# An attention block over short sequences: one copy of x instead of two, V projected before the attention, and the softmax chain run once per two pairs

## What was changed

Nearly the whole kernel is rewritten; what follows is its core. Only the layout `x_t` is loaded. For each pair, ScalarE scales the weights of H and of V in one instruction (`scaled_weights`), and TensorE computes H in plain fp32 in tiles of 64x32 with 224 columns and V in tiles of 64x28 with 64 columns, the V tiles between the chunks of H (`projections`). The means' share goes through 16 one-column products (`bias_products`). Energies of a pair fill four tiles of 28 rows, one per 32 partitions, 16 side by side. The mixing is two products on 448 columns per two pairs, and it picks the diagonal. The chain works on 128x448 elements once per two pairs (a unit); the shift of the softmax moved from VectorE to GpSimd. The transposed attention is used where it lies, with V as the stationary operand (`outputs`). GpSimd's `rest_of_x`, ScalarE's `to_diagonal`, `leading_x` and `z_out`, and VectorE's `rest_of_mean`, `rest_of_weights`, `own_energies` and `channel_square` are gone.

```diff
-X_SLOTS = 10
-RES_SLOTS = 3
-Z_LAG = 2
-O_LAG = Z_LAG + 1
+SIDES = 2
+UNIT = 2
+X_SLOTS = 14
+V_SLOTS = 8
+W_SLOTS = 4
+RES_SLOTS = 4
+O_LAG = 3 * UNIT
...
-        xs = sb("xs", [P, X_SLOTS, SETS, G, EMB])
-        xt = sb("xt", [P, X_SLOTS, HALVES, COLS])
+        xt = sb("xt", [P, X_SLOTS, COLS])
+        wts = sb("wts", [P, W_SLOTS, 2 * EMB])
+        vs = sb("vs", [P, V_SLOTS, N, EMB])
...
-                    load_turned(q)
-                    load_rows(q - Z_LAG)
+            for q in range(X_SLOTS):
+                load(q)
...
 # GpSimd
-            def rest_of_x(p):
...
+            def softmax_shift(u):
+                pool.wait_ge(tmax_ready, u + 1)
+                after(pool, ex_ready, u)
+                nc.gpsimd.tensor_tensor(t3[:], t2[:], tmax[:].unsqueeze(2).to_broadcast([P, NB, SEQ]),
+                                        ALU.subtract).then_inc(t3_ready, 1)
...
 # ScalarE
-            def z_out(p, j):
-            def leading_x(p):
-            def to_diagonal(p, quads):
...
+            def h_out(q):
+                k = q % B_SLOTS
+                act.wait_ge(h_mm, TILES * (q + 1))
+                act.wait_ge(h_bias_ready, q + 1)
+                after(act, e_mm, q)
+                nc.scalar.activation(ht[:], ps_h[:, :, 0:HALF], ACT.Identity, bias=h_bias[:, k:k + 1],
+                                     scale=gscale[:, k:k + 1]).then_inc(ht_ready, 1)
+            def v_out(q):
+                act.wait_ge(v_mm, TILES * (q + 1))
+                after(act, o_mm, q - V_SLOTS + 1)
+                nc.scalar.activation(vs[:, q % V_SLOTS], ps_v[:], ACT.Copy).then_inc(vs_ready, 1)
+            def scaled_weights(q):
...
+                nc.scalar.activation(wts[:, q % W_SLOTS], aw[:], ACT.Copy,
+                                     scale=gscale[:, k:k + 1]).then_inc(wts_ready, 1)
...
 # TensorE
+            def projections(q):
+                w = q % W_SLOTS
+                pe.wait_ge(wts_ready, q + 1)
+                pe.wait_ge(xt_loaded[q % X_SLOTS], fills(q))
+                after(pe, ht_ready, q)
+                after(pe, vs_ready, q)
+                CHUNK = 224
+                per = N // (COLS // CHUNK)
+                for c in range(COLS // CHUNK):
+                    j, at = c * CHUNK // HALF, c * CHUNK % HALF
+                    for d in range(0, EMB, QUAD):
+                        for b in range(SETS):
+                            lo = EMB * b + d
+                            h = nc.tensor.matmul(ps_h[lo:lo + QUAD, j, at:at + CHUNK], wts[batch(b), w, d:d + QUAD],
+                                                 columns(q, c * CHUNK, CHUNK)[batch(b)], start=True, stop=True)
+                            if c == COLS // CHUNK - 1:
+                                h.then_inc(h_mm, 1)
+                    for n in range(per * c, per * (c + 1)):
+                        for r in range(SIDES):
+                            for b in range(SETS):
+                                lo = side(b) + QUAD * r
+                                v = nc.tensor.matmul(ps_v[lo:lo + ROWS, n],
+                                                     columns(q, r * HALF + n * ROWS, ROWS)[batch(b)],
+                                                     wts[batch(b), w, EMB:2 * EMB], start=True, stop=True)
+                                if n == N - 1:
+                                    v.then_inc(v_mm, 1)
+            def bias_products(q):
+                w, k = q % W_SLOTS, q % B_SLOTS
+                pe.wait_ge(wts_ready, q + 1)
+                pe.wait_ge(gneg_ready, groups(q))
+                after(pe, o_bias_ready, q)
+                after(pe, cent_ready, (q - 1) // UNIT - (1 if (q - 1) % UNIT == 0 else 0))
...
+            def mixing(u):
+                pe.wait_ge(en_ready, UNIT * (u + 1))
+                after(pe, cent_ready, u)
+                for s in range(PAIR):
+                    m = nc.tensor.matmul(mixed, part[f"mix{s}"],
+                                         en[:, u % 2, :, :, s].rearrange("p u n k -> p (u n) k"),
+                                         start=s == 0, stop=s == PAIR - 1)
+                m.then_inc(mix_mm, 1)
+            def outputs(q):
+                pe.wait_ge(att_t_ready, q // UNIT + 1)
+                pe.wait_ge(vs_ready, q + 1)
+                after(pe, res_ready, q)
+                for n in range(N):
+                    for r in range(SIDES):
+                        for b in range(SETS):
+                            lo = side(b) + QUAD * r
+                            rows = slice(lo, lo + ROWS)
+                            o = nc.tensor.matmul(ps_o[batch(b), r, n * ROWS:(n + 1) * ROWS],
+                                                 vs[rows, q % V_SLOTS, n],
+                                                 att_t[rows, q // UNIT % 2, q % UNIT, n, 0:ROWS],
+                                                 start=True, stop=True)
+                o.then_inc(o_mm, 1)
+            def energies(q):
+                pe.wait_ge(ht_ready, q + 1)
+                after(pe, en_ready, q)
+                for n in range(N):
+                    for r in range(SIDES):
+                        for b in range(SETS):
+                            lo = side(b) + QUAD * r
+                            e = nc.tensor.matmul(ps_e[lo:lo + ROWS, n * ROWS:(n + 1) * ROWS],
+                                                 ht[batch(b), r, n * ROWS:(n + 1) * ROWS],
+                                                 columns(q, r * HALF + n * ROWS, ROWS)[batch(b)],
+                                                 start=True, stop=True)
                 e.then_inc(e_mm, 1)
...
+            for q in STEPS:
+                u = q // UNIT - 1
+                if has(q):
+                    projections(q)
+                if has(q + 1):
+                    bias_products(q + 1)
+                if q % GN_PAIRS == 0 and has(q + 2):
+                    group_means(q + 2)
+                if q % UNIT == 0 and unit(u):
+                    mixing(u)
+                if has(q - O_LAG):
+                    outputs(q - O_LAG)
+                if has(q):
+                    energies(q)
```

More of the change, by code:

```diff
@@ L35, with conv_preact_kernel @@
 LN_EPS = 1e-5
-def conv_preact_kernel(nc, x_rows, x_t, consts, mask_c, out_t, SEQ, EMB):
-    NP, _, _, SLOTS_G, _ = x_rows.shape
+def conv_preact_kernel(nc, x_t, consts, out_t, SEQ, EMB):
+    NP, _, COLS = x_t.shape
+    HALF = COLS // SIDES
     ROWS = PAIR * SEQ
[L43 to L47, removed]
+    N = HALF // ROWS
+    NB = UNIT * N
+    NU = NP // UNIT
     SCALE = float(EMB) ** -0.5
-    assert NP % GN_PAIRS == 0 and X_SLOTS % GN_PAIRS == 0
-    assert SETS * EMB == P and ROWS <= QUAD and COLS <= 512
+    assert NP % UNIT == 0 and NP % GN_PAIRS == 0 and X_SLOTS % GN_PAIRS == 0
+    assert SETS * EMB == P and ROWS <= QUAD and HALF <= 512 and N * EMB == 1024 and UNIT * N * SEQ <= 448
     with ExitStack() as ctx:
@@ L126, in conv_preact_kernel @@
-        ps_m = psum("ps_m", [P, 512])
[L127 to L133, removed]
+        gneg = sb("gneg", [P, B_SLOTS])
@@ new lines, in conv_preact_kernel @@
+        gscale = sb("gscale", [P, B_SLOTS])
+        h_bias = sb("h_bias", [P, B_SLOTS])
+        o_bias = sb("o_bias", [P, B_SLOTS])
+        en = sb("en", [P, 2, UNIT, N, PAIR, SEQ])
+        esum = sb("esum", [P, NB])
+        cent = sb("cent", [P, NB, SEQ])
+        cg = sb("cg", [P, NB, SEQ])
+        sq = sb("sq", [P, NB, SEQ])
+        ssum = sb("ssum", [P, NB])
+        lve = sb("lve", [P, NB])
+        lln = sb("lln", [P, NB])
+        lrs0 = sb("lrs0", [P, NB])
+        nw = [sb(f"nw{n}", [P, NB]) for n in range(3)]
@@ new lines, in conv_preact_kernel @@
+        lrs = sb("lrs", [P, NB])
+        t1 = sb("t1", [P, NB, SEQ])
+        t2 = sb("t2", [P, NB, SEQ])
+        tmax = sb("tmax", [P, NB])
+        t3 = sb("t3", [P, NB, SEQ])
+        ex = sb("ex", [P, NB, SEQ])
+        den = sb("den", [P, NB])
+        rden = sb("rden", [P, NB])
+        rden_s = sb("rden_s", [P, NB, PAIR])
+        att = sb("att", [P, NB, QUAD])
+        att_t = sb("att_t", [P, 2, UNIT, N, QUAD])
+        ps_h = psum("ps_h", [P, SIDES, 512])
+        ps_v = psum("ps_v", [P, N, EMB])
@@ L202, in after, with has, unit, fills @@
                 eng.wait_ge(semaphore, value)
[L204 to L216, removed]
+        def has(q):
+            return 0 <= q < NP
+        def unit(u):
+            return 0 <= u < NU
+        def fills(q, slots=X_SLOTS):
+            return (q // slots + 1) * DMA
+        def groups(q):
+            return q // GN_PAIRS + 1
+        def columns(q, at=0, n=COLS):
+            return xt[:, q % X_SLOTS, at:at + n]
+        def batch(b):
+            return slice(EMB * b, EMB * b + EMB)
+        def side(b):
+            return EMB * (SETS - 1 - b)
         STEPS = range(-STATS_LEAD, NP + O_LAG + 1)
@@ L221, in _, with load @@
         def _(sp):
[L222 to L233, removed]
-                    load_turned(q)
```

(233 more changed lines are left out.)

536 lines of the change are left out of this document (111 added, 425 removed).

## The computation

```python
def _gn(v, G=32, eps=1e-5):                       # groups of 2 embedding columns, over C and SEQ
    B_, H_, W_, C_ = v.shape
    g = v.reshape(B_, H_, W_, G, C_ // G)
    m = jnp.mean(g, axis=(1, 2, 4), keepdims=True)
    s = jnp.var(g, axis=(1, 2, 4), keepdims=True)
    return ((g - m) / jnp.sqrt(s + eps)).reshape(v.shape)

q, k, v = (jnp.einsum('bcqd,ed->bcqe', x, W) + b for W, b in ((Wq, bq), (Wk, bk), (Wv, bv)))
energy = jnp.einsum('bcqd,bckd->bcqk', q, k)
energy1 = jnp.einsum('al,bclv->bcav', w_c, energy)
energy1 = (energy1 - mu) * rsqrt(var + LN_EPS) * ln_g + ln_b      # layer norm over the last axis, 14 wide
att = softmax(energy1 / EMB ** 0.5, axis=-1)
out = jnp.einsum('bcal,bclv->bcav', att, v)
# the block: x + conv(_gn(x), ...)
```

## Where the time went without the edit

| | before |
|---|---|
| time, median of 3 runs | 589.38 us (588.99 to 590.99) |
| time of the profiled execution, span of its slowest core | 590.8 us |
| TensorE (PE) busy | 470.6 us (80%), 11080 matmuls |
| VectorE (DVE) busy | 529.7 us (90%) |
| ScalarE (ACT) busy | 476.9 us (81%) |
| GpSimd (POOL) busy | 396.2 us (67%) |
| mean granted TensorE clock, slowest core | 0.965 |
| DMA | 94.69 MB, 160 GB/s over the span |

### One profiled run, no edit

The page is one execution under the profiler, slowest core; times in us unless marked ns, Lnnn a source line. Parts: engine busy times, 40 slices in busy tenths (PEclk is TensorE's granted clock), DMA queues, the critical chain, the costliest instruction groups (busy, mean ns, idle before and its releaser), DMA issues. The chain is left out here.

```text
span 590.8 us, 27987 instructions; the slowest of 8 cores (583.1 to 590.8 us)
## 1 busy us (share of the span) xinstructions
PE 470.6 (80%) x11080; PEld 322.9 (55%) x11080; DVE 529.7 (90%) x1480; ACT 476.9 (81%) x961; POOL 396.2 (67%) x650
## 2 busy tenths in 40 slices
PE   1757698698888788888888888888887787988867
PEld 1545475465555555555555665555556555655544
DVE  4698889979999999999999999999899996999863
ACT  2568788788888888888888888888788886888873
POOL 5476747757677766776786677668667676677640
PEclk9979989989999999999999899999899997899998
DMA  8942665664454555445544544654554475531113
GB/s 232 314 166 63 169 146 157 162 185 152 161 199 150 172 176 193 140 165 199 182 147 168 197 150 160 189 171 162 165 187 148 164 187 138 171 133 65 50 50 124
DMA packets 28064, 94.69 MB, mean 160 GB/s; under 512 B 3104, under 2 KB 3232, under 8 KB 27936
## 3 DMA queue, kind: packets, MB, share of 16 engines
q1 hardware_dynamic: 27648, 92.29, 49.5%
q10 hardware_dynamic: 288, 0.62, 0.4%
HBM read 63.54 MB, written 29.36 MB: 157 GB/s over the span
## 5 line engine op out<-in xcount | busy, mean ns | idle before, releaser
L393 ACT ACTIVATE att_bd<-att_t 32x448 f32<-32x448 f32 x256 | 147.3, 575 | 46.9 <-DVE att_t L560 42.2
L291 POOL TENSOR_TENSOR att<-ex,rden_s 128x448 f32<-128x448 f32 x64 | 60.9, 952 | 114.0 <-DVE rden_s L545 114.0
L284 POOL TENSOR_TENSOR x_lo<-xt,x_hi 128x896 fp32r<-128x896 f32 x64 | 123.8, 1935 | 4.0 <-ACT x_hi L374 3.9
L763 PE MATMUL ps_z<-att_bd,xs 128*64 128x112 f32 x2048 | 118.2, 271 | 7.3 <-ACT att_bd L393 3.7
L763 PEld LDWEIGHTS ps_z<-att_bd,xs 128*64 128x64 f32 x2048 | 104.3, 143 | 31.3 <-ACT att_bd L393 27.8
L704 PEld LDWEIGHTS ps_e<-xt,ht 64*28 64x28 f32 x8192 | 75.5, 102 | 77.4 <-issue 73.6
L704 PE MATMUL ps_e<-xt,ht 64*28 64x28 f32 x8192 | 85.4, 195 | 33.6 <-issue 30.7
L345 ACT ACTIVATE ht<-ps_h,h_bias,gscale 128x448 f32<-128x448 f32 x128 | 91.6, 717 | 9.4 <-DVE h_bias L477 6.2
L353 ACT ACTIVATE znt<-ps_z,gshift,gscale 128x448 f32<-128x448 f32 x128 | 90.9, 711 | 4.3 <-PE ps_z L763 4.2
L452 DVE BATCH_NORM_STATS2 stats<-xt 128x6 f32<-128x448 f32 x128 | 79.0, 620 | 5.9 <-DMA xt<-in_x_t 5.9
L499 DVE TENSOR_TENSOR x_lo<-gneg,x_hi 128x1 fp32r<-128x1 f32 x64 | 79.7, 1246 | 1.2
(11 more groups left out here) (62 smaller groups left out, 844.3 us busy)
## 6 DMA issues: line engine op xcount, KB each, us to landing
xs<-in_x_rows SPq DMA_DIRECT2D x64, 512.0 KB, 6.7
xt<-in_x_t SPq DMA_DIRECT2D x64, 448.0 KB, 5.9
out_t<-res SPq DMA_DIRECT2D x64, 448.0 KB, 3.0
const<-in_consts ACTq DMA_DIRECT2D x1, 497.0 KB, 7.0
not_first<-in_not_first ACTq DMA_DIRECT2D x1, 112.0 KB, 9.2
```

Of the source, the lines that this page charges most:

```text
L284: nc.gpsimd.tensor_tensor(x_lo[:, p % 2, :, 0:COLS], xt[:, p % X_SLOTS], x_hi[:, p % 2, :, 0:COLS].bitcast(F32), ALU.subtract).then_inc(x_ ...
L291: nc.gpsimd.tensor_tensor(att[:, :, 0:ROWS].rearrange("p n (s k) -> p n s k", s=PAIR), ex[:].unsqueeze(2).to_broadcast([P, BG, PAIR, SEQ]) ...
L393: nc.scalar.activation(att_bd[q, :, r], att_t[q, :, 0:ROWS], ACT.Copy).then_inc(bd_ready, 1)
L763: z = nc.tensor.matmul(ps_z[j][lo:lo + Z_COLS, (g % GH) * GC:(g % GH + 1) * GC], xs[:, k, b, g, d:d + Z_COLS], att_bd[:, b * G + g].rearra ...
```

## Expected

TensorE was to bound the kernel: H, V, energies, outputs, mixing, biases and means sum to 6.0 to 7.7 us a pair; 64 steps of 6.9 plus some 45 us of filling and draining gave 486 us, range 425 to 560.

## On the chip

Change in run time: +61.1%.

| | before | after |
|---|---|---|
| time, median of 4 runs | 590.18 us (588.99 to 592.47) | 950.69 us (946.76 to 953.67) |
| ratio after / before, 95% interval | | 1.611 (1.605 to 1.617) |
| profiled execution, span of its slowest core | 590.8 us | 948.0 us |
| matmuls, each with a weight load of its own | 11,080 | 27,912 |
| VectorE, ScalarE, GpSimd busy | 529.7, 476.9, 396.2 us | 309.9, 251.0, 259.4 us |

The account below looks back on a forecast made before the run.

Parts of the forecast that it names:

- The work that the other engines lose: VectorE, ScalarE and GpSimd shed copies, remainder of x and a subtraction, falling to 5.6, 4.3 and 4.2 us a pair.
- TensorE sets the end: With the other engines relieved, TensorE's work was to bound the kernel, at 6.0 to 7.7 us a pair.
- The step that failed: TensorE's energies and outputs, 128 instructions each, priced like 128 that took 1.27 us: 2.55 us a pair together.
- The columns' price: TensorE's H at 1.75 and V at 2.0 us a pair with four tiles at once; 3.75 in turn, 2.0 overlapped.
- 45 us of filling: Filling and draining around the 64 steps, taken to stay as before: 590 less 64 times 8.5 us.
- the upper sum of 7.7: TensorE's work in us a pair, the upper end of the summed range from 6.0.
- the middle of 6.9: TensorE's step in us a pair, between 6.0 and 7.7, used for the forecast time.
- The way to slower that was named: Quarter tiles overlap only two at a time: H 3.5, V 4.0, step about 11.5 us, over 700 us; slower 0.13.

## Looking back

### Why the prediction was wrong

The main cause: TensorE ran out of instructions. They come in packets of 256, that is 128 matmuls with their weight loads, and packets came about 4 us apart (median 3.97 us). Where TensorE was through with a packet earlier, it stood still until the next came: 126 stops, 201 us in all, ended 1.1 to 1.7 us after a packet had landed. The change has 2.5 times as many matmuls, 27,912 against 11,080, so 219 packets against 89, and 950.7 us are 4.34 us for each. At the shortest distance of two packets in any trace, 3.2 us, 219 of them take 701 us, an estimate, and that is already more than the 590.2 us before. With 7 of 8 columns of H and 3 of 4 of V and of the mixing left out, and the instructions the same, the kernel still took 916.9 us. With the same columns and V in twice as many products it took 1202.6 us, and with the columns in about half as many products throughout 551.5 us.

- **The work that the other engines lose.** It was forecast that VectorE, ScalarE and GpSimd fall to 5.6, 4.3 and 4.2 us a pair. They fell a little further: 309.9, 251.0 and 259.4 us over 64 pairs are 4.8, 3.9 and 4.1. The mechanism was right, and it bought nothing, since none of the three set the end any more.
- **TensorE sets the end.** Right: TensorE and its stops are 97% of the chain after, and its waits for other engines, read-outs included, are under 30 us. But it was to be TensorE's work that sets the end, and it was its supply.
- **The step that failed** is the one that priced energies and outputs as "128 instructions each like those that took 1.27 us", and summed all of TensorE's work in that manner. The 1.27 us were one burst, with the other 45 matmuls of the pair, most of them larger, spread over the rest of the step, so that the next instructions had time to come; 128 of 173 matmuls of a pair stood in that burst, and it came once in 8.5 us. After, 436 matmuls a pair stand in one burst after another, 3.4 packets, which at 4.06 us are 13.8 us a pair, and with 64 pairs 885 us; filling and draining bring it near the 951 us measured. The sum had each instruction's price, but no term for the pace at which instructions arrive. The page before showed the sign: the largest wait of TensorE was 30.7 us of issue, with no releaser, at those same energies.
- **The columns' price** came out as forecast where it could be read. H and V were forecast at 1.75 and 2.0 us a pair, 3.75 if they run in turn; in the kernel with half as many products they took 1.8 and 2.0 us in one pair, and 4.1 us together in the pair ahead. H ran there in 64x64 tiles, so the price of its 64x32 tiles was not measured. That kernel's 551.5 us, less 45 us of filling, are 7.9 us a pair: near the upper sum of 7.7, without overlap, and not the middle of 6.9. It lies inside the forecast range (425 to 560 us), but it has half of the forecast's instructions, so this does not make the forecast of the change right.
- **The way to slower that was named**, quarter tiles that overlap only two at a time, was not the reason; that its time of over 700 us fits the measured one is luck. Where most of the columns were left out and the tiles kept, the kernel still took 916.9 us, and with half as many products V's 64x28 tiles took 2.0 us a pair, the price of four at once, not 4.0.
- **The granted clock** has no term in the sum, whose prices come from a kernel that ran at 0.965. It fell to between 0.64 and 0.67 on the eight cores' averages, and to its lower level of 1.2 GHz in many stretches that hold a stop (0.50 from 461 to 464 us and from 473 to 477 us, around stops of 2.55 and 2.11 us). It came back to 0.96 when the instructions were halved, so it went with the shortage here. How much of the 361 us it adds by itself was not isolated; if the supply takes 701 us at least, what is left for it, for work longer than the supply, and for filling and draining is about 250 us. In the kernel with few columns the clock stood at 0.50 on the slowest core, and the unshortened outputs took 3.63 us for 128.

The Trainium skill, "Runtime: NRT & Kernel Launch", section "Instruction fetch mechanics", says that each engine's instructions come in blocks of 16 KiB, 256 instructions. The trace agrees: 219 packets of 16.4 KB, and stops after about 128 matmuls with their weight loads. The page also holds that this is mostly hidden. Here it is not: TensorE stood still for over 200 of 948 us, and 64 packets more cost 252 us.

What holds the next packet back is not its transfer, 1.03 us of the 3.97. TensorE goes on 1.42 us after a packet has landed, and the next transfer starts at the earliest 0.99 us after that; the three add up to 3.4 us. What happens in the last two stays open; no run here takes them apart.

### What to carry to other kernels

Count the instructions per microsecond of the engine that is to set the end, and not only its columns: where TensorE was through with 128 matmuls and their weight loads in under about 4 us, one packet after another, the next ones were not there. The rate of a short burst in a trace is not a rate that holds; look for issue waits at that burst first: here they were the sign that it already outran its supply. Where small products can share a stationary operand or be made longer, fewer and longer ones are the lever, and a test that changes count and columns apart tells within two runs which one is paid.

### What the runs showed of the hardware that had not been expected

- Where TensorE was short of instructions, one cost its place in the supply almost whatever it did: with V's 8,192 matmuls cut from 64 to 16 columns, and H and the mixing cut as well, 34 us came back in all, but 8,192 more of 32 columns cost 252 us, 31 ns each.
- Small tiles reach about 10 ns for a matmul with its weight load in a burst (128 in 1.27 us in the kernel before), against 32 ns as the supply's pace (4.06 us for 128).
- TensorE is fed one packet of 256 instructions at a time, it seems: in all the traces, on every core, transfers of the instruction queue start at least 3.2 us apart, though one lasts only about 1 us, and stops end about 1.4 us after one has landed.
- A granted clock of 1.000 can mean that the trace has no record of the clock. In the run with few columns that holds for cores 0, 1, 3, 4 and 6, all printed as 1.000, while core 2 has two records and is printed as 0.527. Yet the outputs' matmuls took a mean of 284 ns on core 0 as on core 2, and the spans were 909.8 and 913.3 us. Durations of one instruction compared across cores tell more there.
